# Between projection and scan of a fused embedding, recurrent-memory and expert kernel: routing inside the projection's block, first key columns and repeated beta loaded at other places

## The chip, the cores and the metric

The kernel runs on one core of a Trainium2 chip, as one launch. The metric is the device time of the whole launch in microseconds; the kernel before takes 1709.97 us (median of three runs, 1708.22 to 1714.25).

The engines are named as the profile names them: PE (TensorE), DVE (VectorE), ACT (ScalarE), POOL (GpSimd) and SP (SyncE), which only issues transfers here. ACT can issue transfers too. The engines have a program each and meet at semaphores.

## What is computed

Sixty-four sequences of 144 tokens (16 image patches, 128 words) are embedded to 256 numbers each. Then comes a recurrent cell over the 144 steps, and at the end a small mixture of experts. What the change touches is the routing of the cell and its first step. Cut to that:

```python
logits = xf @ W_router.T                 # 4 blocks per token
kv, beta, q = ...                        # beta = sigmoid(xf @ W_beta.T + b)
S0 = zeros(batch, 4, 32, 32)
def step(S, ...):
    uw = top2(softmax(logits_t));  uw = uw / (uw.sum() + 1e-8)
    kn = k_t / (norm(k_t) + 1e-6)
    delta = v_t - einsum('bnij,bnj->bni', S, kn)
    S_upd = tanh(beta_t[..., None] * S + delta[..., :, None] * kn[..., None, :])
    S_new = (1.0 - uw) * S + uw * S_upd
    out_t = einsum('bn,bnd->bd', softmax(logits_t), gated(S_new @ q_t))
```

## The kernel before

The work has three stages, each in blocks. A block gives every engine its piece of program, and at a block's end all five engines wait for each other before the next block begins.

**Projection (the block from L253).** Eighteen groups (NG = 18) of 8 time steps for all 64 sequences. Of each group PE projects keys, values, beta, queries and router logits into PSUM (L572); ACT and DVE evacuate them into `opb`, one of two buffers. SP stores them to memory by `store` (8 transfers), `store_columns` (2, keys and queries turned round), `compact` (1, beta drawn together, memory to memory) and `store_parts` (1, beta split in three bf16 parts). DVE makes the parts in `split_beta` (L382 to L388), one group late: the parts of group n - 1 during group n, those of the last group, 17, at the block's end (L442). The logits of all groups are kept in `router_lg`. POOL gathers word embeddings, and then clears `KT` (L317), which will take key columns.

SP issues in program order: `store` and `store_columns` of group n + 1, then `compact` and `store_parts` of group n. Its last work in the block is `load_key_columns(sp, 0, 0)` (L285), eight transfers that the scan needs for its first batch of 8 steps.

**Routing (the block from L613).** DVE computes softmax and top two of all logits in a chain of small operations, each of which waits for the one before it (L650 to L675); ACT adds the exponential (L635); PE turns the weights round (L687); DVE copies them out (L678, L679), and `store_route` writes them to memory, six transfers each from SP and ACT. Beside it SP stores group 17 (L616 to L620) and loads `wout_sb`, and POOL clears `KV[:, 1]` (L630).

**Scan (the block from L746).** 144 steps, each in two halves X = 0 and 1. One half goes through POOL (`decayed` = S times repeated beta, L843, and `keep`, L846), ACT (`seed`, L867, copies `decayed` to PSUM), PE (outer products, L937; retrieval, L908), ACT (two tanh, L871 and L873) and DVE (weighting, L1001, new state, L1007). At its start SP loads `pick_sb` (L816), the parts of beta `KB` (L751, three transfers of 64 KB, in runs of 256 bytes) and `route` (L758, four of 128 KB), while ACT issues the repeated beta `brep` (`load_brep`, L741, eight transfers of 256 KB: two buffers, q = 0 for steps 0 and 1, q = 1 for steps 2 and 3), and then its first seed. PE begins when `ops_in[0]` has counted all operands of batch 0, `KB` among them, and `pick_sb` is there. POOL begins when `brep` q = 0 and `route` are there.

A last stage (from L1041) makes the outputs and runs the experts.

## Time and profile before

| | |
|---|---|
| median of the runs | 1709.97 us |
| the profiled execution: its own time | 1710.2 us |
| its span in the profile | 1708.4 us |
| POOL clears `KT` to the last group's projection | 248.7 to 344 us |
| routing block | 351.5 to 369.3 us |
| loads at the start of the scan | 369.5 to 383.3 us |
| first new state of the scan begins | 392.8 us |
| busy in the span: PE, DVE, POOL, ACT | 1486.7, 1417.0, 1171.6, 829.0 us |

Times of the trace count from the start of the span. The profile is one execution; its own time lies 0.2 us from the median. A busy engine is one with an instruction in flight, and engines wait for each other at semaphores, so that the table's busy times overlap.

### The profile page before, as it was taken

The numbers are of one execution on the slowest core, as the hardware profiler recorded it, in microseconds if no ns is written. First come the engines' busy times: TensorE is split into PE (matmuls) and PEld (weight loads), VectorE is DVE, ScalarE is ACT, GpSimd is POOL, SyncE is SP. The second block draws the span as 40 slices with busy tenths as digits, with TensorE's granted clock in tenths as the row PEclk, the third lists the DMA queues.
The fourth block names the chain that finished last, engine by engine and source line by source line (L and its number), as shares of the span: only waits on it lengthen the run. The fifth ranks groups of instructions, "written<-read, shape, count | busy, mean of one in ns | idle before, by whom it ended". The sixth has DMA issues, their size and how long they took to land. (4 is left out here: it accounts for less than half of the span.)

```text
span 1708.4 us, 38175 instructions
## 1 busy us (share of the span) xinstructions
PE 1486.7 (87%) x13273; PEld 1004.1 (59%) x13273; DVE 1417.0 (83%) x2265; ACT 829.0 (49%) x1482; POOL 1171.6 (69%) x834
## 2 busy tenths in 40 slices
PE   7999999818888898888888888988888888499895
PEld 5666667415555555555555555555555555367794
DVE  4777776548999989999999999899999999488785
ACT  2454545414444444444444444444444444267688
POOL 6554540008888878888888888788888888565450
PEclk9999999959999989999999999899999999799898
DMA  3243332364466536556654665555565562342007
GB/s 130 69 105 109 88 112 80 110 145 74 105 120 114 104 94 127 102 116 122 109 98 113 120 107 113 117 93 112 110 128 103 114 122 60 104 119 63 2 2 222
DMA packets 194855, 177.52 MB, mean 104 GB/s; under 512 B 76253, under 2 KB 179799, under 8 KB 185067
## 3 DMA queue, kind: packets, MB, share of 16 engines
q1 hardware_dynamic: 186618, 171.81, 45.8%
q10 hardware_dynamic: 2928, 2.25, 0.6%
q0 software_dynamic: 5120, 1.05, 0.5%
q8 instruction: 106, 1.74, 0.5%
q14 instruction: 83, 0.67, 0.2%
HBM read 138.76 MB, written 48.73 MB: 110 GB/s over the span
## 5 line engine op out<-in xcount | busy, mean ns | idle before, releaser
L846 POOL TENSOR_TENSOR keep<-S,route 128x1024 f32<-128x1024 f32 x288 | 565.8, 1965 | 0.0
L843 POOL TENSOR_TENSOR decayed<-S,brep 128x512 f32<-128x512 f32 x288 | 372.8, 1295 | 181.6 <-DVE S L1007 151.2
L937 PE MATMUL ps<-delta,KV 16*128 16x128 f32 x4608 | 415.2, 296 | 78.9 <-ACT ps L867 62.2
L937 PEld LDWEIGHTS ps<-delta,KV 16*128 16x128 f32 x4608 | 312.9, 187 | 271.2 <-issue 196.9
L871 ACT ACTIVATE ps<-ps 128x512 f32<-128x512 f32 x288 | 167.6, 582 | 470.8 <-PE ps L937 470.8
L1007 DVE TENSOR_TENSOR S<-ps,keep 128x1024 f32<-128x1024 f32 x288 | 352.8, 1225 | 27.5 <-issue 1.8
L1001 DVE TENSOR_TENSOR ps<-ps,route 128x1024 f32<-128x1024 f32 x288 | 352.1, 1223 | 0.1
L867 ACT ACTIVATE ps<-decayed 128x512 f32<-128x512 f32 x288 | 173.3, 602 | 138.0 <-POOL decayed L843 101.0
L908 PE MATMUL ps<-S,held 128*32 128x128 f32 x4640 | 202.1, 292 | 37.2 <-DVE S L1007 14.5
L925 PE MATMUL ps<-zero 128*128 128x512 bf16 x576 | 225.0, 391 | 0.0
L991 DVE TENSOR_TENSOR ps<-ps,S 128x512 f32<-128x512 f32 x288 | 202.5, 703 | 23.6 <-PE ps L925 13.2
L308 POOL DMA_INDIRECT xcat<-emb_dram,rel_g x128 | 129.0, 1008 | 115.8 <-DVE xcat L334 76.0
L908 PEld LDWEIGHTS ps<-S,held 128*32 128x32 f32 x4640 | 134.6, 159 | 93.7 <-DVE S L1007 91.1
L915 PE MATMUL ps<-KV,consts_sb 128*128 128x256 f32 x580 | 177.0, 388 | 0.0
L873 ACT ACTIVATE ps<-ps 128x512 f32<-128x512 f32 x288 | 166.5, 578 | 0.0
L995 DVE TENSOR_TENSOR delta<-ps,consts_sb 128x256 f32<-128x256 f32 x290 | 123.2, 425 | 38.5 <-PE ps L908 15.5
L921 PE MATMUL ps<-KB,pick_sb 96*128 96x512 bf16 x288 | 111.9, 388 | 19.6 <-DMA KB<-parts_dram 19.6
L915 PEld LDWEIGHTS ps<-KV,consts_sb 128*128 128x128 f32 x580 | 115.6, 200 | 8.3 <-issue 0.4
L572 PE MATMUL ps<-wproj_sb,KV 128*128 128x420 f32 x288 | 106.4, 523 | 4.7 <-DVE KV L402 4.7
L925 PEld LDWEIGHTS ps<-zero 128*128 128x128 bf16 x576 | 56.5, 98 | 81.5 <-issue 48.2
L532 PE MATMUL ps<-wtxt_sb,xcatT 128*128 128x256 f32 (+1 forms) x384 | 88.4, 379 | 0.0
L572 PEld LDWEIGHTS ps<-wproj_sb,KV 128*128 128x128 f32 x288 | 55.3, 192 | 49.2 <-issue 41.9
(180 smaller groups left out, 1687.5 us busy)
## 6 DMA issues: line engine op xcount, KB each, us to landing
brep<-beta_dram SPq DMA_DIRECT2D x280, 256.0 KB, 4.9
kvb_dram<-opb SPq DMA_DIRECT2D x144, 96.0 KB
route<-route_dram SPq DMA_DIRECT2D x72, 128.0 KB, 2.7
out_dram<-held SPq DMA_DIRECT2D x36, 256.0 KB, 3.9
parts_dram<-wtok_sb SPq DMA_DIRECT2D x18, 384.0 KB, 5.0
keyT_dram<-kT SPq DMA_DIRECT2D x18, 256.0 KB, 2.5
KV<-kvb_dram SPq DMA_DIRECT2D x288, 16.0 KB
KV<-kvb_dram SPq DMA_DIRECT2D x36, 128.0 KB
```

The lines of the kernel that those rows point to most:

```text
L843: nc.gpsimd.tensor_tensor(decayed[:, X], S[:, at(1, X)], brep[:, (r // 2) % 2, r % 2, X * UNIT:(X + 1) * UNIT], ALU.mult).then_inc(decayed ...
L846: nc.gpsimd.tensor_tensor(grouped(keep[:, of_half(X)]), grouped(S[:, of_half(X)]), weight(r, 1, X), ALU.mult).then_inc(keep_ready, 1)
L867: nc.scalar.activation(ARG[1][X], decayed[:, X], ACT.Copy).then_inc(seed_b, 1)
L871: nc.scalar.activation(NEW[1][X], ARG[1][X], ACT.Tanh).then_inc(tanh_ready, 1)
L873: nc.scalar.activation(NEW[0][X], ARG[0][X], ACT.Tanh).then_inc(tanh_ready, 1)
L908: mm = nc.tensor.matmul(ps[32 * c:32 * c + 32, X, m * P:(m + 1) * P], key_columns(r // TG, r % TG, s), S[:, f0:f0 + P], start=False, stop= ...
L915: nc.tensor.matmul(R[X], spread_v, KV[:, r // TG, r % TG, 2 * X:2 * X + 2, :].rearrange("p m f -> p (m f)"), start=True, stop=False)
L925: nc.tensor.matmul(ARG[a][X], zero16[:, 0:P], zero16[:], start=True, stop=False).then_inc(arg_open[a], 1)
L937: mm = nc.tensor.matmul(ARG[a][X][:, u * P:(u + 1) * P], KV[32 * c:32 * c + 16, r // TG, r % TG, 2 * X + m, :], delta[32 * c:32 * c + 16, ...
L991: nc.vector.tensor_tensor(ARG[0][X], BETA, S[:, at(0, X)], ALU.mult).then_inc(decay_a, 1)
L1001: nc.vector.tensor_tensor(grouped(new_half(X)), grouped(new_half(X)), weight(r, 0, X), ALU.mult).then_inc(scaled_ready, 1)
L1007: nc.vector.tensor_tensor(S[:, of_half(X)], new_half(X), keep[:, of_half(X)], ALU.add).then_inc(state_ready, 2)
```

## The change

Four edits around the seam between projection and scan:

1. The routing block is dissolved. Its pieces stand at the end of each engine's piece of the projection's block; on DVE the routing stands ahead of the last `split_beta`. On SP, what remains for group 17 is put in another order, the waits for the parts and for the routes stand at the end.
2. `load_key_columns(sp, 0, 0)` is issued ahead of the stores of groups 15 and 16.
3. On POOL, step 0 does not multiply: `no_step` writes zeros to `decayed` and `keep` (the state is zero there), and waits for nothing. The loop over bodies of 16 steps has its first body written out.
4. At the scan's start SP loads `route`, then `pick_sb`, then `KB`; ACT makes its first seed, waits for all operands of batch 0 and for `route`, and only then issues the eight `brep` loads, ahead of its first tanh.

```diff
@@ projection, SP @@
                     for i in range(1, NG // 2 - 1):
+                        if i == NG // 2 - 2:
+                            sp.wait_ge(kt_clear, 1)
+                            sp.wait_ge(kqT_stored[0], 32 * (NG // 2 - 1) + PRIMED)
+                            load_key_columns(sp, 0, 0)
                         stores(i)
+                    store(sp, NG - 1, 1)
+                    store_columns(sp, NG - 1, 1)
                     store_parts(sp, NG - 2, 0)
-                    sp.wait_ge(kt_clear, 1)
-                    sp.wait_ge(kqT_stored[0], 16 * NG + PRIMED)
-                    load_key_columns(sp, 0, 0)
+                    compact(sp, NG - 2, 0)
+                    sp.dma_start(wout_sb[:], w_out).then_inc(wout_in, 16)
+                    compact(sp, NG - 1, 1)
+                    store_route(sp, 0)
+                    store_parts(sp, NG - 1, 1)
+                    sp.wait_ge(compacted, 16 * NG)
+                    sp.wait_ge(kqT_stored[1], 16 * NG + PRIMED)
+                    sp.wait_ge(route_out, 16 * 12)
+                    for u in range(2):
+                        sp.wait_ge(parts_stored[u], PARTS_STORES * (NG // 2) + PARTS_AHEAD + PRIMED)
@@ projection, POOL @@
                     nc.gpsimd.memset(KT, 0.0).then_inc(kt_clear, 1)
+                    pool.wait_ge(p2_ps, NG + PRIMED)
+                    nc.gpsimd.memset(KV[:, 1], 0.0).then_inc(kv_clear, 1)
@@ projection, DVE: the routing, word for word as it stood, ahead of the last split_beta @@
+                    link(nc.vector.tensor_reduce(mx[:], router_lg[:], AX.X, ALU.max))
...
                     split_beta(NG - 1, 1, (NG - 2) * (PARTS_STORES // 2) + PARTS_AHEAD + PRIMED)
@@ projection, ACT @@
+                    act.wait_ge(logits_centred, 1)
+                    nc.scalar.activation(ex, ex, ACT.Exp).then_inc(exp_ready, 1)
+                    store_route(act, 1)
@@ the routing block is gone; scan, SP @@
+                    load_route(0, 0)
                     sp.dma_start(pick_sb[:], pick).then_inc(pick_in, 16)
-                    for u in range(2):
-                        sp.wait_ge(parts_stored[u], PARTS_STORES * (NG // 2) + PARTS_AHEAD + PRIMED)
                     load_beta_parts(0, 0)
-                    load_route(0, 0)
@@ scan, POOL @@
+                    def no_step(X):
+                        nc.gpsimd.memset(decayed[:, X], 0.0).then_inc(decayed_ready, 1)
+                        nc.gpsimd.memset(keep[:, of_half(X)], 0.0).then_inc(keep_ready, 1)
...
+                    def body(i, first):
                         for r in range(BODY):
+                            if first and r == 0:
+                                for X in range(2):
+                                    no_step(X)
                             if r % 2 == 0:
                                 pool.wait_ge(brep_in[(r // 2) % 2], i * 256 + 64 * (r // 4 + 1))
                             if r % TG == 0:
                                 pool.wait_ge(route_in[r // TG], i * 64 + 64)
+                            if first and r == 0:
+                                continue
...
-                    with pool.Fori(0, BODIES) as i:
-                        body(i)
+                    body(0, True)
+                    with pool.Fori(1, BODIES) as i:
+                        body(i, False)
@@ scan, ACT @@
+                    seed((0, 0))
+                    act.wait_ge(ops_in[0], OPS_PER_BATCH)
+                    act.wait_ge(route_in[0], 64)
                     for q in range(2):
                         load_brep(act, q, q)
-                    seed((0, 0))
                     body(0, True, False)
```

How instructions move, in the order in which three engines meet them. Line numbers of the changed kernel differ from those above: its L411 to L417 are `split_beta`, L457 the last write of the keys, L481 to L510 the routing.

DVE, from the last group's keys on, before:

```order
L426 RECIPROCAL knorm<-knorm 128x16
L428 SCALAR_TENSOR_TENSOR opb<-ps,knorm 128x4x128
L382 CAST wtok_sb<-opb 128x4x128
L384 TENSOR_TENSOR beta_in<-opb,wtok_sb 128x512
L386 CAST wtok_sb<-beta_in 128x4x128
L388 TENSOR_TENSOR wtok_sb<-beta_in,wtok_sb 128x4x128
L253 UNCONDITIONAL_BRANCH
L638 UNCONDITIONAL_BRANCH
L650 TENSOR_REDUCE mx<-router_lg 128x72
```

and now, the same place and then the end of the block:

```order
L455 RECIPROCAL knorm<-knorm 128x16
L457 SCALAR_TENSOR_TENSOR opb<-ps,knorm 128x4x128
L481 TENSOR_REDUCE mx<-router_lg 128x72
L482 TENSOR_TENSOR xcat<-router_lg,mx 128x288
L485 MEMSET xcat 128x288
```

```order
L509 COPY xcatT<-ps 96x128
L510 TENSOR_SCALAR xcatT<-ps 96x128
L509 COPY xcatT<-ps 96x128
L510 TENSOR_SCALAR xcatT<-ps 96x128
L411 CAST wtok_sb<-opb 128x4x128
L413 TENSOR_TENSOR beta_in<-opb,wtok_sb 128x512
L415 CAST wtok_sb<-beta_in 128x4x128
L417 TENSOR_TENSOR wtok_sb<-beta_in,wtok_sb 128x4x128
L267 UNCONDITIONAL_BRANCH
```

The four operations of `split_beta` for group 17 have moved from ahead of the routing to behind it; L267 is the block's end.

SP, from the stores of group 17 to the first loads of the scan, before (L614 and L613 bound the routing block, L621 is `wout_sb`, L608 a route store, L816 `pick_sb`, L751 `KB`, L758 `route`):

```order
L232 DMA kvb_dram<-opb 8x8x384 x8
L237 DMA keyT_dram<-kT 128x4x128
L239 DMA qT_dram<-qT 32x4x128
L249 DMA beta_dram<-kvb_dram 4x64x128 x2
L244 DMA parts_dram<-wtok_sb 128x4x384
L621 DMA wout_sb<-w_out_dram 128x256
L608 DMA route_dram<-xcatT 96x4x16 x6
L613 UNCONDITIONAL_BRANCH
L747 UNCONDITIONAL_BRANCH
L816 DMA pick_sb<-pick_dram 128x512
L751 DMA KB<-parts_dram 32x8x128 x3
L758 DMA route<-route_dram 32x1024 x4
```

and now (L262 is a route store, L267 and L733 the only seam that is left, L744 `route`, L803 `pick_sb`, L737 `KB`):

```order
L239 DMA qT_dram<-qT 32x4x128
L244 DMA parts_dram<-wtok_sb 128x4x384
L249 DMA beta_dram<-kvb_dram 4x64x128
L304 DMA wout_sb<-w_out_dram 128x256
L249 DMA beta_dram<-kvb_dram 4x64x128
L262 DMA route_dram<-xcatT 96x4x16 x6
L244 DMA parts_dram<-wtok_sb 128x4x384
L267 UNCONDITIONAL_BRANCH
L733 UNCONDITIONAL_BRANCH
L744 DMA route<-route_dram 32x1024 x4
L803 DMA pick_sb<-pick_dram 128x512
L737 DMA KB<-parts_dram 32x8x128 x3
```

The store of the parts (L244) of group 17 now stands behind the route stores, and the three `KB` loads behind `route`.

ACT, from the end of the routing on, before (L867 is the seed, L871 and L873 the tanh):

```order
L608 DMA route_dram<-xcatT 96x4x16 x6
L613 UNCONDITIONAL_BRANCH
L861 UNCONDITIONAL_BRANCH
L741 DMA brep<-beta_dram 32x2048 x8
L867 ACTIVATE ps<-decayed 128x512
L871 ACTIVATE ps<-ps 128x512
L873 ACTIVATE ps<-ps 128x512
L867 ACTIVATE ps<-decayed 128x512
```

and now (L727 is `load_brep`, L861 the seed, L865 and L867 the tanh):

```order
L262 DMA route_dram<-xcatT 96x4x16 x6
L267 UNCONDITIONAL_BRANCH
L855 UNCONDITIONAL_BRANCH
L861 ACTIVATE ps<-decayed 128x512
L727 DMA brep<-beta_dram 32x2048 x8
L865 ACTIVATE ps<-ps 128x512
L867 ACTIVATE ps<-ps 128x512
L861 ACTIVATE ps<-decayed 128x512
```

The eight `brep` loads stand between the first seed and the first tanh.

## Rows read from the trace of the kernel before

**Rows 1.** Stretches: start:end, us, busy PE, PEld, DVE, ACT, POOL, PEclk, DMA share, GB/s

```profile
369.30:383.30 14.00, 0.03 (x1) 0.06 (x2) 2.21 (x5) 0.00 (x0) 0.00 (x0) 0.50 0.96 206
411.00:414.00 3.00, 2.84 (x36) 2.04 (x37) 2.80 (x5) 1.19 (x3) 2.52 (x3) 1.00 0.88 86
500.00:1400.00 900.00, 805.32 (x8896) 517.82 (x8892) 839.26 (x961) 419.02 (x750) 772.55 (x481) 0.98 0.57 111
```

**Rows 2.** Timeline of PE (idle before and its releaser in brackets); waits of SP

```profile
383.27 0.59 PE L921 MATMUL ps<-KB,pick_sb 96*128 96x512 bf16 x1 [19.62 <-DMA KB<-parts_dram]
...
SPq L625 <- DMA route_dram<-xcatT: 1.8, 1, 1.8
```

**Rows 3.** Timeline of DVE: start us, us, engine, line, operation, output, input, count

```profile
347.37 0.69 DVE L428 SCALAR_TENSOR_TENSOR opb<-ps,knorm 128x512 f32<-128x512 f32 x1
348.87 0.43 DVE L382 CAST wtok_sb<-opb 128x512 bf16<-128x512 f32 x1 [0.81 <-ACT opb L475]
...
350.51 0.69 DVE L388 TENSOR_TENSOR wtok_sb<-beta_in,wtok_sb 128x512 bf16<-128x512 f32 x1
351.56 0.45 DVE L650 TENSOR_REDUCE mx<-router_lg 128x72 f32<-128x288 f32 x1 [0.35 <-PEq L253]
...
357.38 0.45 DVE L665 TENSOR_REDUCE tot<-xcat 128x72 f32<-128x288 f32 x1
...
363.90 0.28 DVE L679 TENSOR_SCALAR xcatT<-ps 96x128 f32<-96x128 f32 x1
```

**Rows 4.** Timeline of SP: transfers issued around the seam

```profile
351.59 5.15 SPq L232 DMA_DIRECT2D kvb_dram<-opb  x8
...
359.62 0.77 SPq L244 DMA_DIRECT2D parts_dram<-wtok_sb  x1
...
364.20 2.97 SPq L608 DMA_DIRECT2D route_dram<-xcatT  x6
369.47 0.37 SPq L816 DMA_DIRECT2D pick_sb<-pick_dram  x1
...
371.34 1.84 SPq L758 DMA_DIRECT2D route<-route_dram  x4
```

**Rows 5.** Timeline of SP in the last groups of the projection

```profile
304.41 0.54 SPq L244 DMA_DIRECT2D parts_dram<-wtok_sb  x1
314.62 6.10 SPq L232 DMA_DIRECT2D kvb_dram<-opb  x8
```

**Rows 6.** POOL's clearing of KT, DVE's tensor_scalar beside it (ns min/median/max), DVE timeline

```profile
248.65 4.39 POOL L317 MEMSET held<- 128x5120 f32 x1
...
L364 DVE TENSOR_SCALAR KV<-held,mv,rstd x4: 396/402/1071, 252.1 to 253.8; 128x256 f32<-128x256 f32 x4
...
346.87 0.18 DVE L424 TENSOR_SCALAR knorm<-knorm 128x16 f32<-128x16 f32 x1 [0.75 <-ACT knorm L471]
```

**Rows 7.** Timeline of ACT from the last projection to the first steps, and of POOL

```profile
344.06 0.60 ACT L463 ACTIVATE ksq<-ps 128x512 f32<-128x512 f32 x1 [7.26 <-PE ps L572]
...
350.68 0.57 ACT L483 ACTIVATE qT<-ps 32x512 f32<-32x512 f32 x1
...
369.48 3.74 ACTq L741 DMA_DIRECT2D brep<-beta_dram  x8
388.09 0.60 ACT L867 ACTIVATE ps<-decayed 128x512 f32<-128x512 f32 x1 [34.83 <-PE ps L925]
390.37 0.58 ACT L871 ACTIVATE ps<-ps 128x512 f32<-128x512 f32 x1 [1.68 <-PE ps L937]
...
394.12 1.28 POOL L843 TENSOR_TENSOR decayed<-S,brep 128x512 f32<-128x512 f32 x1 [2.21 <-DVE S L1007]
```

**Rows 8.** us from issue to landing: parts 318 to 362, brep 398 to 402, brep 366 to 374

```profile
DMA to landing us min/median/max: 4.8/4.9/5.6
...
DMA to landing us min/median/max: 3.2/4.5/5.6
...
DMA to landing us min/median/max: 3.8/8.3/12.5
```

More of the change, by code:

```diff
@@ L251, in compact, with store_route @@
                              ).then_inc(compacted, 16)
+            router_step, route_ready, route_ps = sem("router_step"), sem("route_ready"), sem("route_ps")
+            logits_centred, exp_ready, routeT_ready = sem("logits_centred"), sem("exp_ready"), sem("routeT_ready")
+            route_out = sem("route_out")
+            CT = TILES // 3
+            def store_route(eng, tp):
+                for k in range(3):
+                    for h in range(2):
+                        eng.wait_ge(routeT_ready, 2 * k + h + 1)
+                        eng.dma_start(
+                            route_d[:, CT * k:CT * k + CT, :, tp, h].rearrange("g k n s -> (k n) g s"),
+                            routeT[0:NB * CT, k, h, B * tp:B * tp + B].rearrange("p (g s) -> p g s", g=NB)
+                        ).then_inc(route_out, 16)
             with nc.Block() as block:
@@ new lines, in _ @@
+                    link(nc.vector.memset(rank, 0.0))
+                    for m in range(3):
+                        behind = slice(m + 1, 4)
+                        own = router_lg[:, :, m].unsqueeze(2).to_broadcast([P, TILES, 3 - m])
+                        link(nc.vector.tensor_tensor(cmp[:, :, behind], own, router_lg[:, :, behind], ALU.is_ge))
+                        link(nc.vector.tensor_tensor(rank[:, :, behind], rank[:, :, behind], cmp[:, :, behind], ALU.add))
+                        link(nc.vector.tensor_reduce(tot[:], cmp[:, :, behind], AX.X, ALU.add))
+                        link(nc.vector.scalar_tensor_tensor(rank[:, :, m], rank[:, :, m], float(3 - m), tot[:],
+                                                            ALU.add, ALU.subtract))
@@ new lines, in _ @@
+                    link(nc.vector.tensor_scalar(rank, rank, 2.0, None, ALU.is_lt))
+                    dve.wait_ge(exp_ready, 1)
+                    link(nc.vector.tensor_reduce(tot[:], ex, AX.X, ALU.add))
+                    link(nc.vector.reciprocal(tot[:], tot[:]))
+                    link(nc.vector.tensor_tensor(ex, ex, per_tile(tot[:]), ALU.mult))
+                    link(nc.vector.tensor_scalar(sm[:], ex, 0.5, None, ALU.mult))
+                    link(nc.vector.tensor_tensor(ex, ex, rank, ALU.mult))
@@ new lines, in _ @@
+                    link(nc.vector.tensor_reduce(tot[:], ex, AX.X, ALU.add))
+                    link(nc.vector.tensor_scalar(tot[:], tot[:], 1e-8, None, ALU.add))
+                    link(nc.vector.reciprocal(tot[:], tot[:]))
+                    link(nc.vector.tensor_tensor(ex, ex, per_tile(tot[:]), ALU.mult))
+                    nc.vector.tensor_copy(rank, ex).then_inc(route_ready, 1)
+                    for k in range(3):
+                        dve.wait_ge(route_ps, k + 1)
+                        nc.vector.tensor_copy(routeT[0:NB * CT, k, 0, :], ps[0:NB * CT, k, 0:P]).then_inc(routeT_ready, 1)
+                        nc.vector.tensor_scalar(routeT[0:NB * CT, k, 1, :], ps[0:NB * CT, k, 0:P], -1.0, 1.0,
+                                                ALU.mult, ALU.add).then_inc(routeT_ready, 1)
```

84 lines of the change are left out of this document (9 added, 75 removed).

## The prediction

> **What bounds the kernel now.** I read the stretches first [rows 1]. In the scan's steady part, 900 us of it, DVE is busy for 839.26 us and the granted clock is 0.98 of full speed: the scan fills its time, and none of the four edits touches a step after the first. The stretch at its start is another matter: for 14.00 us no engine computes but DVE with 2.21 us, and the transfer engines are busy to 0.96 at 206 GB/s. The timeline of PE says for whom: it sat idle for 19.62 us until `KB` landed, and began at 383.27 [rows 2]. So the seam is a chain of three links, and I price the change link by link: (a) from the last group's keys to the first transfer issued by the scan, (b) from there to the landing of `KB`, (c) from there to the pace of the scan.
>
> Today these are: keys written at 348.06 (347.37 + 0.69) [rows 3], first issue at 369.47 [rows 4], PE's start 13.80 us later at 383.27, then ACT's first seed at 388.09 and first tanh at 390.37 [rows 7].
>
> **Link a, the end of the projection.** The routing started at 351.56, behind `split_beta` (348.87 to 351.20) and a block's end. Now it follows the keys directly, at about 348.11: 3.45 us earlier. Against that, POOL's clearing of `KV[:, 1]` moves to where PE's last projection ends, 344.06 (ACT's square starts there) [rows 7]. The clear of 5120 elements took 4.39 us [rows 6], so this one of 4096 takes 3.51 and ends at 347.57. Beside the earlier clear, a tensor_scalar that started at 252.1 took 1071 ns instead of some 400, ending 0.1 to 0.2 us behind the clear's end at 253.04: DVE was held. The tensor_scalar at 346.87 (0.18 us) falls into the moved clear in the same way, and should end at 347.72 instead of 347.05: 0.7 us on DVE's path. The Trainium skill (SBUF — State Buffer, Who interferes with whom) calls this an exclusive lock on a shared port pair, and says that a VectorE instruction with at most one SBUF input outside the two-port modes does not contend; by it the reduce and the PSUM reads in the same stretch run on, and only this one operation is held, which gives the same 0.7.
>
> So the routing starts 2.75 us earlier and ends at 361.43 instead of 364.18 (363.90 + 0.28) [rows 3]. ACT's exponential stays hidden: ACT is free at 351.25 (350.68 + 0.57) [rows 7], and DVE comes to need it at 357.38 - 2.75 = 354.6.
>
> But the chain does not end there: `split_beta` of group 17 now stands behind the routing, 2.33 us (348.87 to 351.20), so that its parts are ready at 363.76 where they were at 351.20, and the block now waits for their landing. The store takes 4.8 to 5.6 us, median 4.9 [rows 8]: landed at 368.7. SP is not late for it: its issues for group 17 ran from 351.59 to 360.4 [rows 4] and can now start at 348.8; six route stores of 2.97 us follow the routing. From the last landing to the first issue there were 0.5 us (364.20 + 2.97 + 1.8 of wait [rows 2] = 368.97, then 369.47). First issue now: 369.2. **Link a gives -0.3 us**, not the 3.45 that the routing gains; the late parts take the rest. Bounds: -1.1 (the tensor_scalar not held, fastest landing) to +0.5 (slowest landing, beside the route stores).
>
> **Link b, the loads.** Today 8 x 256 KB of `brep` on ACT's queue and 256 + 3 x 64 + 4 x 128 KB on SP's, 3008 KB in all, share the engines, and `KB` lands when nearly all has moved. Now `brep` waits, and 960 KB are left. I need the fixed part: in the scan four `brep` loads (1024 KB) landed 5.6 us behind the issue of the last, which came 1.3 us after the first [rows 8], so 6.9 us in all; at 206 GB/s their 1.05 MB take 5.1, leaving 1.8. The 960 KB (0.98 MB) then need 4.8 + 1.8 = 6.6 us, and 0.5 is added for `KB`'s short runs of 256 bytes: 7.1 us instead of 13.80. **Link b gives -6.7 us.** Bounds: the last `KB` load is issued about 3.2 us after the first issue (1.84 for `route` [rows 4], 0.37 for `pick_sb`, two of `KB`), and of the `brep` loads, four times as large, the fastest landed in 3.2; so I take 6.3 as the least (-7.5); with `KB`'s 192 KB at the 86 GB/s of a stretch in which such a load ran [rows 1], 2.3 us instead of 1.0, it is 7.9 (-5.9).
>
> The rule that speaks against this edit: by the Trainium skill (DMA: Bandwidth & Descriptors, Queues, rings and completion order) each engine takes turns between the queues that have work, and consumes one queue's descriptors in order. By the first half, `brep` on the other queue should have cost `KB` a share and not all of 13.8 us; by the second, `route`, now issued ahead of `KB` on the same queue, costs it 512 KB, an estimated 2.5 us at the measured rate. The row bears out the end (`KB` late, with short runs against long ones), and my 6.6 counts all 960 KB ahead of PE's start, so the sum is the same by both.
>
> **Link c, the first step.** ACT's eight issues take 3.74 us [rows 7] and now stand between seed and first tanh. The seed ends 0.60 after its start, at 388.69 on today's clock; the issues end at 392.43, where the tanh began at 390.37: 2.06 us late. Everything behind it (second tanh, weighting, new state) is a chain and moves with it. **Link c gives +2.1 us.** The cleared first step on POOL gives nothing: in step 0 ACT's seed waited for PE, not for POOL (34.83 us, releaser PE) [rows 7]; its worth is only that `brep` may come later. POOL needs `brep` for step 1 where it started at 394.12, 10.85 us after `KB` landed, now 12.9. The first four are issued from 5.4 us after it (388.69) and land 6.9 later, at 12.3: just in time, by 0.6 us. The bound above is a wait; none below, since the issues can't overlap the tanh on one engine.
>
> **At nothing:** the key columns' eight loads. They move into SP's gap between 304.95 (304.41 + 0.54) and 314.62 [rows 5], 9.7 us wide for some 5 us of work. If it overran, the store of group 15 would be late, whose buffer is wanted again only for group 17, from 344.06 on [rows 7]. At their old place they delayed nothing either: SP's next issue stood behind a block's end, at 351.59. POOL's longer program and the weights' load likewise lie beside other work.
>
> **Sum:** -0.3 - 6.7 + 2.1 = -4.9 us, against the profiled execution's own 1710.2 us (span 1708.4): **1705.3 us**. That execution lies 0.2 above the median of 1709.97. About 0.3%, 5.1 us, is what a measurement of this kernel can tell from no change, so that faster by more means under 1704.8.
>
> **Rivals.**
> 1. *It gains more.* DVE isn't held, and `KB` lands as soon as issue allows: -1.1 - 7.5 + 2.1 = -6.5, **1703.7**. For it: the tensor_scalar has 16 elements only, the held one had 256; transfers of SP are spread over 1.8 us before `KB` is issued, so part of the data has moved by then. Against: the rate of 206 GB/s was a full queue's.
> 2. *`KB` is slow by itself.* If the short runs, not the company of `brep`, made it late, so that the 0.98 MB move at 86 GB/s [rows 1], the loads take 11.4 + 1.8 = 13.2 us: -0.3 - 0.6 + 2.1 = +1.2, **1711.4**. For it: the stretch at 411. Against: that stretch was at a share of 0.88 with other short runs in it.
> 3. *The other side: `brep` late for step 1.* It now starts 5.4 us behind `KB`'s landing instead of beside it, and POOL, next ACT's seed and PE wait behind it. In today's full queue such loads took up to 12.5 us [rows 8]. Issued at 6.8 (the fourth), landed at 19.3 where POOL started at 10.85: link c becomes +8.5, the sum -0.3 - 6.7 + 8.5 = +1.5, **1711.7**, slower than before. It decides from a landing 11 us behind the fourth issue. For it: 0.6 us of slack. Against: the queue is empty then but for the second four, which stand behind.
> 4. *The change doesn't shorten the wait:* if PE's start hung on `pick_sb` or on the key columns and not on `KB`. The wait names `KB`, and the key columns were issued a whole block earlier. I fold this into the second rival.
>
> **How the numbers follow.** Chances: forecast 0.60 (by its bounds 1703.3 to 1707.3), rival 1 0.20, rival 2 0.10, rival 3 0.10. The range goes to 1701.5 below, for both bounds of rival 1 and the spread of a median, and to 1709.5 above, where it leaves out the rivals 2 and 3. Faster by over 0.3%: rival 1 and a third of the forecast, 0.40. Slower by over 0.3% (above 1715.1): the tail of rival 3, with a late block's end on top, 0.04. The rest, 0.56, is within.
>
> **What would show it.** Right: the first transfer of the scan at 369 us, within 0.5 of today's; the last `split_beta` ending near 363.8 with the block's end waiting for the parts; PE's first product near 376.3; the first tanh some 9.2 us after it; POOL in step 1 released by the new state. Wrong: PE's wait for `KB` still above 12 us (rival 2); POOL's step 1 released by the `brep` transfer (rival 3); the tensor_scalar of group 17 at 0.18 us (rival 1); a scan whose steady part takes other than today's time, for which nothing here has a term.

## The result, and the profile after

The changed kernel takes 1699.38 us (median of 12 runs), the kernel before 1707.52 us on the same chip: a ratio of 0.9945, 95% interval 0.9932 to 0.9958. It is faster by 0.55%, some 9 us, where 4.9 were forecast. (The ratio on record is not the quotient of these two medians, which is 0.9952: by the ratio it is 9.4 us, by the medians 8.1.) The profiled execution took 1701.05 us, with a span of 1698.9.

I measure link a from ACT's square of the last group, since the projection's length differs by up to 3.0 us between the traces (the square starts between 342.64 and 345.64). That square starts at 345.53 here and at 344.06 before [rows 7].

Link a, the end of the projection. The timelines of ACT, POOL, DVE and SP, pieces of each; the columns are start, duration, engine (a q behind it: its transfer issues), line, operation, out<-in, shapes and count, and in brackets the idle time before and its releaser:

```profile
345.53 0.60 ACT L533 ACTIVATE ksq<-ps 128x512 f32<-128x512 f32 x1 [7.26 <-PE ps L645]
```

```profile
345.56 3.51 POOL L346 MEMSET KV<- 128x4096 f32 x1 [92.46 <-PE ps L645]
```

```profile
348.35 0.75 DVE L453 TENSOR_SCALAR knorm<-knorm 128x16 f32<-128x16 f32 x1 [0.76 <-ACT knorm L541]
...
349.42 0.69 DVE L457 SCALAR_TENSOR_TENSOR opb<-ps,knorm 128x512 f32<-128x512 f32 x1
350.03 0.44 DVE L481 TENSOR_REDUCE mx<-router_lg 128x72 f32<-128x288 f32 x1
...
362.35 0.28 DVE L510 TENSOR_SCALAR xcatT<-ps 96x128 f32<-96x128 f32 x1
...
364.18 0.69 DVE L417 TENSOR_TENSOR wtok_sb<-beta_in,wtok_sb 128x512 bf16<-128x512 f32 x1
```

```profile
361.61 2.96 SPq L262 DMA_DIRECT2D route_dram<-xcatT  x6
364.90 0.39 SPq L244 DMA_DIRECT2D parts_dram<-wtok_sb  x1
368.87 1.73 SPq L744 DMA_DIRECT2D route<-route_dram  x4
370.65 0.42 SPq L803 DMA_DIRECT2D pick_sb<-pick_dram  x1
371.12 1.42 SPq L737 DMA_DIRECT2D KB<-parts_dram  x3
```

POOL's clear takes the 3.51 us worked out for it, and the tensor_scalar of 16 elements takes 0.75 instead of 0.18: it starts at 348.35, beside the clear, and ends with it (349.07 and 349.10). The reduce of the routing follows the keys' last write directly. `split_beta` ends at 364.87, 19.34 behind the square. What I had not seen is SP: the parts, issued at 364.90, have landed and the scan's first transfer is issued 3.97 later, where I had 4.9 of landing and 0.5 to the issue. The view of SP's waits from 355 to 372 us has a wait for the parts at L312, SP's last line in the block (us in total, times, longest). The view of L244 has the landing times for the last two groups:

```profile
SPq L312 <- DMA parts_dram<-wtok_sb: 0.8, 1, 0.8
```

```profile
L244 SPq DMA_DIRECT2D parts_dram<-wtok_sb x2: 389/418/448, 356.6 to 364.9; - x2
...
DMA to landing us min/median/max: 3.5/3.8/4.0
```

Link b, the loads, from PE's timeline and from the busy times by window (start:end, us, busy PE, PEld, DVE, ACT and POOL with counts, granted clock, share of the transfer engines, GB/s):

```profile
374.78 0.58 PE L917 MATMUL ps<-KB,pick_sb 96*128 96x512 bf16 x1 [12.67 <-DMA KB<-parts_dram]
```

```profile
368.90:374.80 5.90, 0.02 (x1) 0.05 (x2) 2.21 (x5) 0.00 (x0) 2.76 (x4) 0.50 0.57 167
...
500.00:1400.00 900.00, 785.15 (x8831) 517.52 (x8948) 844.48 (x968) 422.46 (x756) 778.45 (x485) 0.99 0.57 112
```

The wait is still for `KB`, but from the first issue on it lasts 5.91 us, not 13.80, at 167 GB/s instead of 206 [rows 1]: the transfer engines no longer limit it, the issues do. The last of three `KB` issues starts at about 372.07 (371.12 and two thirds of 1.42), and 2.7 us later PE runs.

Link c, the first step, from the timelines of ACT, DVE and POOL:

```profile
379.27 0.60 ACT L861 ACTIVATE ps<-decayed 128x512 f32<-128x512 f32 x1 [24.22 <-PE ps L921]
379.35 3.66 ACTq L727 DMA_DIRECT2D brep<-beta_dram  x8
383.05 0.58 ACT L865 ACTIVATE ps<-ps 128x512 f32<-128x512 f32 x1 [3.19 <-issue]
```

```profile
385.86 1.23 DVE L1003 TENSOR_TENSOR S<-ps,keep 128x1024 f32<-128x1024 f32 x1 [0.47 <-DVE ps L997]
```

```profile
387.26 1.27 POOL L831 TENSOR_TENSOR decayed<-S,brep 128x512 f32<-128x512 f32 x1 [15.61 <-DMA brep<-beta_dram]
```

ACT's issues stand in front of the first tanh as expected, but they begin 0.08 us behind the seed's start, not at its end: the two overlap by 0.5. The tanh comes 8.27 behind PE's start, 7.10 before. POOL starts step 1 when `brep` has landed, 0.17 behind the end of the state's write (385.86 + 1.23): `brep` was just in time, here slightly late.

From the square to the first new state, two executions each: 48.76 and 49.68 us before, 40.33 and 40.64 after. That is **-8.7 us at the seam**, where -4.9 were forecast.

And one thing that no step of mine had. In the steady scan DVE runs without a gap but for 0.09 us between operations. Its timeline in the kernel before, around 620 us:

```profile
620.80 1.22 DVE L1001 TENSOR_TENSOR ps<-ps,route 128x1024 f32<-128x1024 f32 x1
622.47 1.22 DVE L1007 TENSOR_TENSOR S<-ps,keep 128x1024 f32<-128x1024 f32 x1 [0.44 <-issue]
```

A stop of 0.44 us with nothing to wait for. The busy times by window behind it, and PE's products of that line before and behind it:

```profile
622.00:638.00 16.00, 15.36 (x111) 9.16 (x109) 10.81 (x14) 5.02 (x9) 10.60 (x7) 0.57 0.32 75
```

```profile
621.81 1.49 PE L937 MATMUL ps<-delta,KV 16*128 16x128 f32 x16 [0.23 <-ACT ps L867]
...
626.68 2.52 PE L937 MATMUL ps<-delta,KV 16*128 16x128 f32 x16
```

PE's granted clock is 0.57 over these 16 us: half speed (1.2 of 2.4 GHz) for 13.7 us, in which DVE is busy 10.81 us of 16 and a half step lasts 5.7 instead of 3.69 us. Before, DVE stops four times (622.47, 856.93, 1086.72, 1321.38), and the clock fell behind two of the four. After, it stops once:

```profile
1153.48 1.22 DVE L997 TENSOR_TENSOR ps<-ps,route 128x1024 f32<-128x1024 f32 x1
1155.15 1.23 DVE L1003 TENSOR_TENSOR S<-ps,keep 128x1024 f32<-128x1024 f32 x1 [0.44 <-issue]
```

```profile
1156.00:1170.00 14.00, 12.77 (x92) 8.27 (x95) 9.30 (x12) 4.96 (x9) 9.63 (x6) 0.53 0.15 37
```

Its clock falls behind that one, 13.7 us long. So the spans of the first two traces differ by -9.5 us, which is: projection +1.5, seam -8.4, first four half steps +3.0, rest of the scan -5.7, last stage +0.1.

### The profile page after: what moved, and what is told of

Its sections match the earlier page's. It is cut to its first block and busy times, and to the rows that moved or that the text cites. A ratio compares the mean times of both kernels' runs of the same rounds, so it can differ in the third digit from the quotient of the medians.

```text
span 1698.9 us, 37971 instructions
## 1 busy us (share of the span) xinstructions
PE 1466.0 (86%) x13128; PEld 1005.9 (59%) x13273; DVE 1417.3 (83%) x2265; ACT 829.4 (49%) x1482; POOL 1169.8 (69%) x834
## 5 line engine op out<-in xcount | busy, mean ns | idle before, releaser
L865 ACT ACTIVATE ps<-ps 128x512 f32<-128x512 f32 x288 | 167.6, 582 | 471.0 <-PE ps L933 467.8
L861 ACT ACTIVATE ps<-decayed 128x512 f32<-128x512 f32 x288 | 173.3, 602 | 126.3 <-POOL decayed L831 99.0
L921 PE MATMUL ps<-zero 128*128 128x512 bf16 x431 | 166.7, 387 | 0.2 <-ACT ps L867 0.2
L867 ACT ACTIVATE ps<-ps 128x512 f32<-128x512 f32 x288 | 166.2, 577 | 0.0
```

The lines of the kernel that those rows point to most:

```text
L861: nc.scalar.activation(ARG[1][X], decayed[:, X], ACT.Copy).then_inc(seed_b, 1)
L865: nc.scalar.activation(NEW[1][X], ARG[1][X], ACT.Tanh).then_inc(tanh_ready, 1)
L867: nc.scalar.activation(NEW[0][X], ARG[0][X], ACT.Tanh).then_inc(tanh_ready, 1)
L921: nc.tensor.matmul(ARG[a][X], zero16[:, 0:P], zero16[:], start=True, stop=False).then_inc(arg_open[a], 1)
```

## Experiments

One table first, since the texts below refer to it. All times in us. Where a column is a difference, it is against before: "time" is the ratio less one, times the median of before in that comparison; "seam" is a + b + c against 49.22, the mean of the two traces of before. a, b are my links, c runs from PE's start to the first new state. "Scan" runs from the fifth to the last new state. Stops of DVE are counted in half steps behind the start of the scan; low is the time at half clock from 400 to 1440 us. Beyond that, in every trace, the clock falls with the scan's end.

| kernel | ratio, 95% interval | time | a | b | c | seam | scan | stops | low |
|---|---|---|---|---|---|---|---|---|---|
| before | | | 25.41 | 13.80 | 9.55 | | 1058.2 | 62, 124, 186, 248 | 27.3 |
| e12_before_again | 0.9995 (0.9979 to 1.0010) | -0.9 | 25.28 | 13.01 | 11.39 | | 1051.4 | 62, 124, 186, 248 | 11.8 |
| after | 0.9945 (0.9932 to 0.9958) | -9.4 | 23.34 | 5.91 | 11.08 | -8.9 | 1052.5 | 207 | 13.7 |
| e13_after_again | 0.9924 (0.9903 to 0.9944) | -13.0 | 23.30 | 5.94 | 11.40 | -8.6 | 1052.6 | 207 | 13.7 |
| e1_routing_only | 0.9960 (0.9944 to 0.9976) | -6.8 | 23.02 | 11.00 | 13.56 | -1.6 | 1049.0 | 207 | 3.4 |
| e2_scan_only | 0.9954 (0.9936 to 0.9972) | -7.9 | 25.65 | 6.77 | 11.04 | -5.8 | 1058.0 | 62, 124, 186, 248 | 27.3 |
| e3_brep_first | 0.9986 (0.9966 to 1.0006) | -2.4 | 23.11 | 16.76 | 9.68 | +0.3 | 1052.4 | 207 | 18.3 |
| e4_brep_by_sp | 0.9922 (0.9897 to 0.9947) | -13.3 | 23.07 | 6.07 | 9.68 | -10.4 | 1052.3 | 207 | 13.7 |
| e5_kb_first | 0.9910 (0.9882 to 0.9939) | -15.4 | 23.36 | 4.60 | 11.41 | -9.9 | 1049.4 | 207 | 3.4 |
| e7_combined | 0.9903 (0.9875 to 0.9930) | -16.6 | 23.22 | 4.76 | 9.89 | -11.4 | 1050.2 | 207 | 6.8 |
| e16_kb_clear | 0.9938 (0.9914 to 0.9962) | -10.6 | 23.23 | 4.64 | 10.77 | -10.6 | 1052.5 | 207 | 13.7 |
| e8_split_first | 0.9923 (0.9898 to 0.9948) | -13.2 | 24.99 | 5.95 | 11.40 | -6.9 | 1052.4 | 207 | 13.7 |
| e9_dve_pad | 0.9969 (0.9954 to 0.9984) | -5.3 | 26.46 | 13.33 | 10.12 | +0.7 | 1052.6 | 39 | 13.7 |
| e14_dve_pad4 | 0.9945 (0.9928 to 0.9962) | -9.4 | 24.94 | 13.31 | 9.26 | -1.7 | 1047.6 | 103 | 0.0 |
| e15_dve_pad48 | 0.9986 (0.9969 to 1.0002) | -2.4 | 30.43 | 12.94 | 9.89 | +4.0 | 1047.6 | 261 | 0.0 |
| e11_after_pad | 0.9943 (0.9923 to 0.9963) | -9.7 | 25.10 | 5.96 | 11.03 | -7.1 | 1051.8 | 101, 163, 225 | 10.2 |
| e10_extra_block | 0.9939 (0.9915 to 0.9963) | -10.4 | 23.87 | 5.89 | 10.97 | -8.5 | 1052.4 | 41, 103, 207 | 10.3 |

Between the two executions of after, a and b repeat within 0.1 us; between those of before, a does within 0.13 and b within 0.8. c, the low clock and the scan do not repeat so well. The two comparisons of after differ by 3.6 us in "time", which is how far such a number is good.

**Each half alone.** e1 has edits 1 and 2, e2 edits 3 and 4 of the change, nothing else.

> Edits 1 and 2 alone: the routing stands in the projection's block and the key columns are loaded early, while the scan starts as before (brep issued first by ACT, route last by SP, POOL multiplies in step 0). Theory A, read from the changed kernel's trace: from ACT's square of the last group to the scan's first transfer 23.3 us (before 25.4), then 13.8 us to PE's first product as before, 7.1 to the first tanh; total about 2.1 us less than before, ratio 0.9988. Rival B, the step of the prediction: only 0.3 us less, since the late parts take the gain back, ratio 0.9998. Rival C: the early key columns matter by themselves, and the 13.8 us shrink by more than 1.

> Edits 3 and 4 alone: blocks as before, but route, pick and KB are loaded without brep beside them, brep is issued by ACT behind its first seed, and POOL's first step is cleared. Theory A: 25.4 us to the first transfer, 5.9 from there to PE's first product instead of 13.8, first tanh 8.3 behind it instead of 7.1, first new state 11.1 instead of 9.5: 6.4 us less than before, ratio 0.9963. Rival B: the 7.9 us need the early key columns too, and PE's first product stays over 8 us behind the first transfer. Rival C, on the clock: if ACT's hold of the first tanh makes PE's granted clock fall back to 0.50 within the first four half steps, it falls here too, and the first four half steps take 18.3 us instead of 14.7; if the fall in the changed kernel's trace was one of those that come anywhere, it need not.

At the seam the halves nearly add up: -1.6 and -5.8 make -7.4, against -8.7 together, with a spread of 1.8 in c between two traces of before. Within e1 the links moved more than their sum: b is 11.00, 1.9 less than the shortest of the five traces that load in the same way (before, e12, e9, e14, e15: 12.94 to 13.80), and c is 13.56, 2.2 to 4 more than before. Why b is shorter is open, in a single trace. Why c took it back shows in the timelines of PE, POOL and ACT:

```profile
377.46 0.59 PE L905 MATMUL ps<-KB,pick_sb 96*128 96x512 bf16 x1 [17.45 <-DMA KB<-parts_dram]
```

```profile
383.28 1.26 POOL L827 TENSOR_TENSOR decayed<-S,brep 128x512 f32<-128x512 f32 x1 [36.30 <-DMA route<-route_dram]
```

```profile
384.57 0.60 ACT L851 ACTIVATE ps<-decayed 128x512 f32<-128x512 f32 x1 [31.61 <-POOL decayed L827]
```

PE has `KB` at 377.46, but POOL multiplies in step 0 only when `route`, loaded last, is there, and ACT's first seed waits for POOL. In e12, e9, e14 and e15 too the profile names POOL as the seed's releaser; only in the first trace of before is it PE, 1.3 us behind POOL. So in the kernel before an early `KB` alone would have met the wait for `route` next; `route` first and the cleared step remove that one.

The times are -6.8 and -7.9. In e1 over 5 us come from elsewhere: its scan takes 1049.0 us in its trace, where before has 1058.2 and 1051.4.

**Who holds `KB`.** e3 is after with `brep` issued first, as before:

```diff
@@ scan, ACT @@
-                    seed((0, 0))
-                    act.wait_ge(ops_in[0], OPS_PER_BATCH)
-                    act.wait_ge(route_in[0], 64)
                     for q in range(2):
                         load_brep(act, q, q)
+                    seed((0, 0))
```

> The changed kernel with one thing undone: ACT issues the eight brep loads at the scan's start and makes its first seed then. Theory A: brep's 2 MB are what holds KB, so PE's first product comes 13 to 14 us behind the first transfer instead of 5.9, the first tanh 7.1 behind that; against the changed kernel +7.9 - 1.5, so about 2 us less than before, ratio 0.999. Rival B: the order route, pick, KB on SP's queue or the key columns out of the way did it, and the first product stays under 8 us: ratio 0.994.

PE's timeline in e3:

```profile
383.49 0.59 PE L915 MATMUL ps<-KB,pick_sb 96*128 96x512 bf16 x1 [23.30 <-DMA KB<-parts_dram]
```

Link b is back, and longer (16.76): the company of `brep` holds `KB`, and its short runs do not. The extra 3.0 to 3.7 us over before fit the order on SP's queue, on which `route`'s 512 KB now stand ahead of `KB`. The Trainium skill (DMA: Bandwidth & Descriptors, Queues, rings and completion order) states that a queue's descriptors are consumed in order; my estimate from it was 2.5 us.

**What ACT's issues cost.** e4 is after with the eight loads issued by SP, behind the same two waits.

```diff
@@ scan, SP, behind load_beta_parts(0, 0) @@
+                    sp.wait_ge(ops_in[0], OPS_PER_BATCH)
+                    sp.wait_ge(route_in[0], 64)
+                    for q in range(2):
+                        load_brep(sp, q, q)
@@ scan, ACT @@
-                    act.wait_ge(ops_in[0], OPS_PER_BATCH)
-                    act.wait_ge(route_in[0], 64)
-                    for q in range(2):
-                        load_brep(act, q, q)
```

> The changed kernel, but SP issues the brep loads, behind its waits for the operands of batch 0 and for route; ACT has only its seed ahead of the first tanh. Theory A: 5.9 us to PE's first product as in the changed kernel, then 7.1 to the first tanh and 9.5 to the first new state instead of 8.3 and 11.1: 1.5 us less than the changed kernel, ratio to before 0.994. brep lands about 8.7 us behind PE's start, ahead of POOL's step 1 at 10.9. Rival B: brep beside PE's first products is late and POOL's step 1 is released by it. Rival C on the clock: without ACT's hold the granted clock does not fall back in the first four half steps, here and in every run of this form; if it falls here, the hold is not its cause.

ACT's timeline in e4, then SP's:

```profile
376.71 0.60 ACT L865 ACTIVATE ps<-decayed 128x512 f32<-128x512 f32 x1 [24.23 <-PE ps L921]
378.99 0.58 ACT L869 ACTIVATE ps<-ps 128x512 f32<-128x512 f32 x1 [1.68 <-PE ps L933]
```

```profile
372.00 3.57 SPq L727 DMA_DIRECT2D brep<-beta_dram  x8
```

The first tanh now waits for PE, 2.28 behind the seed instead of 3.78, so ACT's price is 1.5 us; c falls by 1.4 to 1.7.

**The order on SP's queue.** e5 is after with `KB`, `pick_sb`, `route` instead of `route`, `pick_sb`, `KB`.

> The changed kernel, but SP loads KB, then pick, then route at the scan's start. In the changed kernel's trace PE's first product came 5.91 us behind the first transfer, 2.7 us behind the issue of the last KB load: if the wait is set by when that load is issued (theory A), it now comes some 4.7 us behind (KB and pick are issued in 1.9 us, a load lands in 2.7 to 3.0), 1.2 us less. Rival B, the recorded working: the 0.98 MB in the queue set it, and KB ahead of route's 512 KB gains 2.5 us. Rival C: KB's own short runs set it, and nothing is gained. In the steady scan one stop of DVE of 0.44 us with a fall of the granted clock behind it, as in the changed kernel, near half step 207.

Link b gains 1.3 (5.91 to 4.60), though `KB` is issued 2.15 us earlier (1.73 + 0.42). It is not the 2.5 that the rate alone gives for 512 KB. PE's timeline says what ends the wait now:

```profile
371.00 0.58 PE L917 MATMUL ps<-KB,pick_sb 96*128 96x512 bf16 x1 [11.39 <-DMA pick_sb<-pick_dram]
```

It is `pick_sb`, issued behind `KB`, and no longer `KB`; e7 and e16 show the same.

**All that had helped.** e7 is e5 and e4, with POOL's clear held until DVE has written the last keys; e16 is the same without e4's edit.

```diff
@@ projection, POOL @@
-                    pool.wait_ge(p2_ps, NG + PRIMED)
+                    pool.wait_ge(kn_ready, NG + PRIMED)
                     nc.gpsimd.memset(KV[:, 1], 0.0).then_inc(kv_clear, 1)
```

> Three edits together on the changed kernel: KB, pick, route in this order; brep issued by SP behind its waits for batch 0 and route; POOL clears KV[:, 1] only when DVE has written the last keys. By the terms: -1.2 (KB), -1.5 (ACT free for the first tanh), -0.6 (the tensor_scalar back at 0.18 us), 3.3 us less than the changed kernel, ratio to before 0.992. Rival: brep, issued later since it waits for route, which now lands last, comes too late for POOL's step 1 and takes back 1 us; or the first half steps fall to the low clock as in the changed kernel, and only the terms ahead of PE's start are seen.

> The changed kernel with KB, pick, route in this order and POOL's clear behind the last keys; ACT issues brep as in the changed kernel. Seam: from ACT's square to the scan's first transfer 22.7 us instead of 23.3, then 4.6 to PE's first product instead of 5.9, first new state 11.4 behind it: 1.8 us less than the changed kernel. One stop near half step 207, since no instruction of DVE moves. Ratio to before near 0.991, as the form with the clear where it was (0.991) and within 1 us of it; rival: the block's end hangs on the landing of the parts in a way that gives the 0.6 us back.

DVE's timeline in e7, the operation that the clear held:

```profile
345.54 0.17 DVE L453 TENSOR_SCALAR knorm<-knorm 128x16 f32<-128x16 f32 x1 [0.76 <-ACT knorm L541]
```

The hold is gone: 0.17 again. Link a gets only 0.1 of it. In both kernels `split_beta` ends 18.8 behind the square instead of 19.34, but the parts land later after their issue, as the view of e16's store shows:

```profile
L244 SPq DMA_DIRECT2D parts_dram<-wtok_sb x2: 388/424/460, 354.7 to 362.5; - x2
...
DMA to landing us min/median/max: 3.9/3.9/3.9
```

So the 0.57 us that the hold costs DVE are almost nothing on the chain: the landing takes them up.

e16 was expected within 1 us of e5 and came out 4.8 us slower by "time", with a seam 0.7 shorter. In its trace a fall of 13.7 us sits behind the stop at 207, in that of e5 one of 3.4. By their intervals e5, e7 and e16 can't be ranked; by the medians e5 (1693.6) and e7 (1694.2, against 1710.5) are the fastest of the study.

**Late parts.** e8 is after with the last `split_beta` ahead of the routing, as before.

> The changed kernel with the last split_beta ahead of the routing, as it was before. Theory A: the parts land early, and the block's end hangs on the last route store: routing 2.3 us later (plus 0.8, since split_beta waits for ACT's sigmoid), its last store issued 2.97 us behind and landed 2.2 later; from ACT's square of the last group to the scan's first transfer 23.9 us instead of 23.3, so 0.5 us slower than the changed kernel, ratio near 0.995. Rival B, the prediction's working: the late parts cost the changed kernel 2 us or more, and this form starts the scan 1 us or more sooner. The scan's stops may move, since four instructions change place but not number: by theory A they stay near 207.

Link a becomes 1.7 longer (24.99 for 23.30), so the place behind the routing is the cheaper one for the parts. The time of the whole doesn't show the 1.7: medians of 1698.64 and of 1698.32 for e13 in the same comparison. Where they went I can't say; a spread of this size lies between two comparisons of one kernel.

**The stops.** e9, e14 and e15 are before with nothing changed but 16, 4 or 48 writes of one unused column ahead of the routing; e11 is after with 16 of them. The outputs stay as they are, and this work is added:

```diff
@@ DVE, ahead of the routing's first link (e9; e14: range(4), e15: range(48)) @@
+                    for _ in range(16):
+                        link(nc.vector.memset(tot[:, 0:1], 0.0))
```

> The kernel before, with sixteen one-column memsets chained ahead of DVE's routing: work of 1 to 3 us and nothing else. In the trace of before, DVE stops for 0.44 us with no semaphore to wait for at 622.47, 856.93, 1086.72 and 1321.38 us, and the granted clock falls to 0.50 for some 14 us behind the first and third of them, 5 us each. In the kernels with the routing in the projection's block there is one such stop. Theory A: these stops belong to where DVE's program lies when it is fetched; sixteen more instructions ahead of the scan move them to other half steps than 62, 124, 186 and 248, or change their number. Rival B: they belong to time or to the scan's own traffic, and stay at these half steps. Rival C: it is the routing's place, not the count of instructions, that changes them, and the padded kernel shows the four stops as before, with 1 to 3 us on its time.

> The kernel before with four one-column memsets chained ahead of the routing: 0.5 us of work. Theory A: the stops of DVE depend on the layout; if they leave the half steps 62, 124, 186, 248 or change their number, four instructions are enough to do it. The time is then before + 0.5 - 2 us for each stop fewer (the sixteen memsets gave 3 stops fewer and 5 us less). Rival B: the time does not follow the stops, and the ratio is 1.000 whatever their number.

> The same with 48 memsets: 5.9 us of work by the 1.95 us of sixteen, ratio 1.0035 if nothing else happens (rival B). Theory A: other places or another number of stops; with one stop it is as fast as before (5.9 - 6), with four it is 5.9 us slower.

> The changed kernel with the same sixteen memsets chained ahead of DVE's routing, 2.0 us of work by the padded kernel before, on the path to the block's end. Theory A: the stop near half step 207 moves; whether the scan gets longer or shorter is open, between 1049 (no fall) and 1058 us (two falls). Seam 2.0 us longer in the first of its three parts, 25.3 instead of 23.3. Rival: the stop stays at 207, so that it belongs to the routing's place in the block, and the ratio is 0.9957.

The operation behind e14's one stop, from DVE's timeline, and the windows' row:

```profile
771.94 0.42 DVE L997 TENSOR_TENSOR delta<-ps,consts_sb 128x256 f32<-128x256 f32 x1 [0.49 <-PE ps L910]
```

```profile
500.00:1400.00 900.00, 783.97 (x8877) 517.56 (x8998) 849.31 (x973) 424.17 (x759) 781.66 (x487) 1.00 0.57 112
```

This stop lies ahead of an operation that always follows PE, so that the profile names PE; PE's products ended at 771.45, 0.49 before it. The stops at 39 in e9 and at 207 in e10 are of the same kind.

Four writes of one column make the kernel before faster by 0.55%, as much as the whole change in its own comparison. The granted clock is 1.00 over the 900 us, DVE is busy for 849.31 of them where it was 839.26 [rows 1], and the scan takes 1047.6 us. The mean granted clock of every run is known: 0.9688 over the eleven of e14, 0.9620 over the 23 of before beside them. By the 1.1 us for each 0.001 worked out under the controls below, that is an estimated 7.5 of the 9.4 us. With forty-eight writes the one stop is at yet another place, the trace has no fall, and link a pays 5.0 us, which leaves -2.4, nothing by its interval. In after, padding moved the stops too, to three places.

**Is it the block?** e10 is after plus a block between projection and scan in which each engine only counts up a semaphore.

```diff
+        extra = sem("extra")
+        with nc.Block() as block:
+            @block.sync
+            def _(sp):
+                sp.sem_inc(extra, 1)
...
```

> The changed kernel with one more block between projection and scan, in which each engine only counts up a semaphore: the seam of blocks that the change removed is back, without its work. Its price at the seam should be some 0.5 us (from the last landing to the next issue in before). Theory A: DVE's stops in the scan depend on the layout of the engines' programs, and with the block back they are four again, at half steps 62, 124, 186, 248, with two falls of the clock: 5 to 6 us slower than the changed kernel, ratio to before near 0.998. Rival B: one stop, near half step 207, as in the changed kernel, and the ratio stays near 0.995.

No: the four stops did not come back. They moved, as with padding, to three other places, and link a lost 0.5 us. A block's end by itself costs that little.

**Controls.** e12 and e13 are the kernels before and after, unchanged.

> The kernel before, unchanged, as a control. Ratio 1.000. Theory A (the stops of DVE belong to the layout of the program): its profile shows them at half steps 62, 124, 186 and 248 again, with falls of the granted clock behind 62 and 186, and 1058 us from the fifth to the last new state. Rival B (they come at random): other places or another number.

> The changed kernel, unchanged, as a control. Ratio 0.9945. Theory A: one stop near half step 207 and 1052.5 us from the fifth to the last new state, and at the seam 23.3, 5.9 and 8.3 us as before. Open: whether its granted clock falls again within the first four half steps (17.8 us from the first to the fifth new state in its first profile, 14.7 in before).

DVE's timeline in e12, and its busy times behind the stop:

```profile
627.58 1.22 DVE L1007 TENSOR_TENSOR S<-ps,keep 128x1024 f32<-128x1024 f32 x1 [0.44 <-issue]
```

```profile
626.00:642.00 16.00, 13.91 (x152) 8.62 (x149) 14.72 (x17) 7.29 (x13) 13.61 (x10) 1.00 0.32 76
```

The four stops are at the same half steps as in the first trace of before, so they belong to the program. The fall doesn't: behind the same stop, 62 half steps in, the clock stays at 1.00. Low clock in this execution was 11.8 us: 5.0 in the first four half steps, 3.4 behind the second stop, 3.4 behind the fourth. That such falls come and go fits the spread of before (1702.3 to 1715.2 over the runs of e12). Only two of its runs have a trace, but the mean granted clock of every run is known: over the 88 runs of before beside the experiments it goes from 0.956 to 0.969, and the time goes against it (correlation -0.94, 1.1 us for each 0.001). A stretch of 3.4 us at half clock is 0.001 of the span. So the spread of before goes with the low clock; where it lay in the runs without a trace is not known.

## Why the prediction was wrong

The sign and the order of the three links were right; the time lies below the range. All three links were mis-sized in the same direction, and there is a part for which the prediction had no term.

- **Link a** was put at -0.3 us and is -2.0 (25.41 and 25.28 to 23.34 and 23.30). The routing moved as forecast, and the hold of the tensor_scalar was 0.57 for 0.7, of which by e7 and e16 only 0.1 counts in the link. The step that failed is "the late parts take the rest": I took the landing of the parts at the median of [rows 8], 4.9 us, and 0.5 us from landing to first issue. Here both together took 4.0; the landings were 3.5 and 4.0, and the last one must be the 3.5 (364.90 + 3.5 = 368.4, while with 4.0 it would land at 368.90, behind the issue at 368.87). The rows were of the projection's stream, with eleven other stores in each group, and at the end mainly the route's stores are near; that this made it quicker is argued, from no run of its own. Another 0.4 came before it. e8, with early parts, has the longer link a (24.99), so their place was no loss. My bound of -1.1 used the fastest landing of the same crowded rows.
- **Link b** was put at -6.7 and is -7.5 (13.80 and 13.01 to 5.91 and 5.94). The forecast counted all bytes ahead of PE's start at the crowded rate; in fact issue bounds it. The lower bound, 3.2 + 3.2, had the right form, and the last landing took 2.7. e3 shows that the cause was right, and rules out rival 2. The same crowd held `route` as well: the claim that "the cleared first step on POOL gives nothing" rested on one trace in which PE was last by 1.3 us, and e1 shows POOL's first step, waiting for `route`, as the next wait.
- **Link c** was put at +2.1 and is +0.8 in the mean to the first new state. ACT's issues do stand ahead of the tanh, but beside the seed: my "issues end at 392.43" began at the seed's end. e4 measures their price as 1.4 to 1.7. The two traces of before differ here by 1.8 (9.55 and 11.39), and PE's clock was low through the first half steps in the second, so 0.8 is soft.
- **Rival 3** did not decide, but was near: POOL's step 1 was released by `brep` in one trace of after, 0.17 us behind the state's write, and by the state in the other.
- **Rival 1** had the right side and still too little: -6.5 for -8.7. Its first condition, that DVE is not held, did not hold. The bounds of the links add up to 1703.7 and 1706.9, not to the 1703.3 and 1707.3 that the prediction gives for its forecast; 1699.38 is outside either.
- **"A scan whose steady part takes other than today's time, for which nothing here has a term"**: this came true. DVE's stops go from four places to one in e1, which has edits 1 and 2, and of these only edit 1 touches DVE's program; in e2 the four stay where they were. That e1's -6.8 against -1.6 at its seam is mostly this is an inference from its one trace. In the whole change it is hard to see since in after a fall sits behind the one stop that is left, in both traces. Across the traces, the scan is close to 1047.4 + 0.365 times the low clock within it (27.3: 1057.4 for 1058.2; 13.7: 1052.4 for 1052.5; 0: 1047.4 for 1047.6), so a fall of 13.7 us costs 5.0. The largest miss is 1.5 us (e12, with 6.8 us low within its scan and four stops: 1049.9 for 1051.4).

So the time is 8.7 us of seam, 3.8 more than forecast, and between nothing and 4 us of the rest (time less seam: -0.5 in the one comparison, -4.4 in the other). Of the 5.9 us by which 1699.38 misses 1705.3, 2.7 are the base: I stood on an execution of 1710.2, and before ran at 1707.52 beside after. The other 3.2 (-8.1 for -4.9) are what the links gained beyond the forecast, less what the clock took back. The 0.55% alone would not prove this, as four padding writes gave as much; the seam is shown by the traces, two of each kernel.

**Open.** Why DVE stops where it does. In before the stops are 62 half steps apart and padding moves them; that a far position in the program (loading of code, for instance) is behind it is an inference that no run isolates. Why the clock falls behind some stops and not behind others, and for how long: behind the stop at 207 it was 3.4 us in e1 and e5, 6.8 in e7 and 13.7 in after. What lets it fall in the first four half steps of some executions: ACT's issues aren't it, as e4 and e7 have it too (19.0 and 19.6 us for these half steps), and the program alone isn't, as before took 14.7 in one trace and 19.4 in the other. And what each of the four edits is worth alone; they were tried in pairs.

## What to carry to other kernels

Take a landing time from a row in which the queue is as full as yours will be: here the last store of a stage landed in 3.5 us, and the same store in the thick of it in 4.8 to 5.6. Here, too, once the crowd of transfers was gone, the wait was the issues (3.2 us) plus one landing (2.7), not bytes over the measured rate. When two queues share the engines, issue what the next stage waits for first and let the rest wait for a semaphore, issued by an engine that has nothing behind it (`KB` first was worth 1.3 us, `brep` by SP 1.4 to 1.7). Ask also which wait comes next when the first is gone: here it was `route`, then `pick_sb`. And before a difference of half a per cent is put down to an edit of a long unrolled program, pad the kernel before by a few harmless instructions: here four of them gave 0.55%.

## What the hardware showed that I had not expected

- DVE stops of 0.44 us, released by nothing (gaps are 0.09 otherwise), at places that repeat for one program and move when instructions are added: 62, 124, 186, 248 before; 103 with four more instructions; 207 after.
- Behind such a stop PE's granted clock can halve, mostly for 13.7 us, sometimes for 3.4 or 6.8, though DVE paused for 0.44 only. All falls between 400 us and the scan's last steps sit at a stop, but for the end of those that begin in the first half steps; e14 and e15, each with one stop, had none in their traces.
- Transfer issues of ACT start 0.08 us behind the start of the activation ahead of them: they share its 0.6 us.
- POOL's clear holds a DVE operation as small as 16 elements until it is done (0.75 us for 0.18). The Trainium skill (SBUF — State Buffer, Who interferes with whom) has this lock on the shared pair of ports, and the trace agrees.
